# Row maxima of attention on the whole TensorE array, with loads in portions

**Trace summary.** One profiled execution on the slowest core, in us unless ns is written; L12 is line 12 of the kernel. 1 busy time (PEld: TensorE's weight loads), 2 busy tenths in 40 slices (PEclk: granted clock), 3 DMA queues, 4 the chain that ended last, 5 costly groups with the idle time before them and its releaser, 6 DMA issues. The chain is left out here.

```text
span 6001.3 us, 130719 instructions
## 1 busy us (share of the span) xinstructions
PE 5741.0 (96%) x44912; PEld 2060.3 (34%) x44912; DVE 5197.2 (87%) x9694; ACT 4037.2 (67%) x4877; POOL 194.9 (3%) x151
## 2 busy tenths in 40 slices
PE   7899999999999999999999999999999999999666
PEld 5333323333333333333333333333333333211344
DVE  4677789999999999999999999999999999700488
ACT  3111117777777777777777777777777777899367
POOL 2000100000000000000000000000000000000221
PEclk8555559999999999999999999999999999999878
DMA  6532140020030020300301203003012000000511
GB/s 166 118 83 64 64 77 11 6 45 5 7 43 6 18 32 6 45 5 7 43 6 19 31 6 44 5 7 43 6 21 28 6 6 4 6 6 6 179 53 41
DMA packets 193553, 205.97 MB, mean 34 GB/s; under 512 B 57250, under 2 KB 171365, under 8 KB 192869
## 3 DMA queue, kind: packets, MB, share of 16 engines
q1 hardware_dynamic: 189352, 188.15, 15.1%
q10 hardware_dynamic: 3584, 9.64, 0.5%
HBM read 117.87 MB, written 79.23 MB: 33 GB/s over the span
## 5 line engine op out<-in xcount | busy, mean ns | idle before, releaser
L820 ACT ACTIVATE P<-st_ps 128x896 f32<-128x896 f32 x4200 | 3624.0, 915 | 1088.4 <-PE st_ps L724 1082.9
L846 DVE TENSOR_REDUCE tile_max<-s_ps 128x1 f32<-128x448 f32 x7700 | 4266.1, 618 | 88.6 <-PE s_ps L719 34.9
L724 PE MATMUL st_ps<-A,B 64*128 64x448 bf16 x16800 | 2322.3, 350 | 18.2 <-issue 3.1
L719 PE MATMUL s_ps<-B,A 63*128 63x448 bf16 x7700 | 2103.0, 360 | 24.1 <-DVE tile_max L846 16.9
L733 PE MATMUL o_ps<-P,V 128*17 128x448 f32 x16800 | 1986.0, 545 | 0.9 <-ACT P L820 0.9
L719 PEld LDWEIGHTS s_ps<-B,A 63*128 63x128 bf16 x7700 | 546.9, 93 | 2097.3 <-DVE tile_max L846 1856.5
L724 PEld LDWEIGHTS st_ps<-A,B 64*128 64x128 bf16 x16800 | 937.3, 95 | 631.4 <-ACT P L820 251.1
L471 DVE TENSOR_REDUCE tile_max<-s_ps 128x1 f32<-128x448 f32 x700 | 404.2, 619 | 192.8 <-PE s_ps L339 190.4
L733 PEld LDWEIGHTS o_ps<-P,V 128*17 128x17 f32 x16800 | 279.0, 95 | 463.5 <-issue 433.3
L1072 DVE RECIPROCAL rec<-c_ps 112x48 f32<-112x48 f32 x28 | 12.4, 442 | 399.9 <-PE c_ps L1015 396.7
L533 ACT CAST parts<-qk_ps 128x448 bf16<-128x448 f32 x84 | 44.7, 532 | 333.7 <-PE qk_ps L362 333.7
(11 more groups left out here) (122 smaller groups left out, 1709.2 us busy)
## 6 DMA issues: line engine op xcount, KB each, us to landing
qk_scratch<-parts SPq DMA_DIRECT2D x84, 336.0 KB, 2.2
A<-qk_scratch SPq DMA_DIRECT2D x288, 98.0 KB, 6.5
B<-qk_scratch SPq DMA_DIRECT2D x288, 98.0 KB, 7.4
ctx_scratch<-ctx_sb SPq DMA_DIRECT2D x84, 224.0 KB, 2.0
cx<-ctx_scratch SPq DMA_DIRECT2D x28, 672.0 KB, 5.4
v_scratch<-v_sb SPq DMA_DIRECT2D x28, 357.0 KB, 4.1
V<-v_scratch SPq DMA_DIRECT2D x12, 816.0 KB, 13.6
pe_sb<-in_pe SPq DMA_DIRECT2D x28, 336.0 KB, 4.7
```

What stands on the lines that cost most here:

```text
L719: nc.tensor.matmul(s_ps[:, (first_bank[g] + t) % SB, 0:TILE], A[g][at, r, 0, k * CHUNK:(k + 1) * CHUNK], B[g][at, r, 0, m * TILE:(m + 1) * ...
L724: return nc.tensor.matmul(st_ps[:, r, e, 0:TILE], B[g][at, r, s, k * CHUNK:(k + 1) * CHUNK], A[g][at, r, s, it * TILE:(it + 1) * TILE], st ...
L820: nc.scalar.activation(P[:, (g + step) % PB, r, :, :], st_ps[:, r, :, 0:TILE], ACT.Exp).then_inc(p_done, 1)
L846: nc.vector.reduce_max(tile_max[:, e, r, k, m:m + 1], s_ps[:, (first_bank[g] + t) % SB, 0:TILE], axis=AX.X).then_inc(s_read, 1)
```

**Timings so far.**

| what | value |
|---|---|
| time, median of 3 runs | 6011.49 us (6010.83 to 6012.86) |
| the profiled execution's own time | 6003.04 us |
| its span in the profile | 6001.3 us |
| mean granted TensorE clock | 0.921 |
| TensorE (PE) busy | 5741.0 us, 96% |
| VectorE (DVE) busy | 5197.2 us, 87% |
| ScalarE (ACT) busy | 4037.2 us, 67% |
| GpSimd (POOL) busy | 194.9 us, 3% |

**Reference program.**

```python
h = tokens(x) + positions                              # [4, 3136, 192]
n = layernorm(h)
q, k, v = (split_heads(n @ W.T + b) for W, b in ...)   # 12 heads of 16
scores = q @ k.T / sqrt(16) + chebyshev_bias(alphas)   # order 5, by (key - query) position
h = h + merge_heads(softmax(scores) @ v)
h = h + ffn(layernorm(h))                              # 192 -> 768 -> 192, quantised
```

**Change tried.**

- The first pass's queries also go into a buffer Z of their own with one 128-row array for each `e`; GpSimd sets it to zero at the start, and only the rows of head `e` are filled. A maxima matmul takes Z[:, r, e] and all 128 rows of B[0], instead of rows `e * 64` to `e * 64 + 62` of A[0] and B[0].
- The bias functions are made for two tiles of tokens in each of units 0 to 3 instead of one tile in each of units 0 to 6, and stored after unit 3.
- The loads that the maxima need come in portions: bias rows after unit 5, one of three products of queries and keys after each of units 7, 8 and 9. Maxima begin at unit 10 instead of 9 (`FROM`). The other loads into A and B come in portions too, after units 12 to 23.

```diff
-    FROM = TILES + 2
+    FROM = TILES + 3
...
+        Z = sb("Z", [128, PAIRS, 2, PADDED], BF16)
...
-                if u == TILES - 1:
+                if u == 3:
                     sp.wait_ge(kb_cast, 1)
                     sp.dma_start(kb_d, kb_b).then_inc(consts_out, 16)
                     sp.wait_ge(g_done, TILES)
                     sp.dma_start(g_d.rearrange("s r t -> r s t"), g_parts).then_inc(consts_out, 16)
-                if u == TILES:
-                    batch_stored(qk_out, QK_TILES)
-                    for n in range(len(PARTS[0])):
-                        load_qk(sp, A[0], B[0], qk_d, 0, 0, n, slice(0, TILES), scores_in)
+                if u == 5:
                     sp.wait_ge(consts_out, 32)
+                    sp.wait_ge(z_cleared, 1)
+                    load_bias_queries(sp, Z, lambda e: e, lambda e: e * HALF_ROWS + QK_ROWS, g_d, 0, 0, scores_in)
+                    load_bias_keys(sp, B[0], kb_d, range(1), scores_in)
+                if TILES <= u < TILES + 3:
+                    n = u - TILES
+                    if n == 0:
+                        batch_stored(qk_out, QK_TILES)
+                    load_product(sp, Z, lambda e: e, qk_d, PARTS[0][n][0], 0, 0, n, slice(0, TILES), scores_in)
+                    load_keys(sp, B[0], qk_d, 0, 0, n, slice(0, TILES), scores_in)
...
                 def slot(j):
                     for t in slot_tiles(u, j):
                         k, r, m, e = of_tile(t)
-                        at = slice(e * HALF_ROWS, e * HALF_ROWS + MAX_ROWS)
                         pe_.wait_ge(s_read, t + 1)
-                        nc.tensor.matmul(s_ps[:, t % 2, 0:TILE], A[0][at, r, 0, k * CHUNK:(k + 1) * CHUNK],
-                                         B[0][at, r, 0, m * TILE:(m + 1) * TILE], start=True, stop=True).then_inc(s_full, 1)
+                        nc.tensor.matmul(s_ps[:, t % 2, 0:TILE], Z[:, r, e, k * CHUNK:(k + 1) * CHUNK],
+                                         B[0][:, r, 0, m * TILE:(m + 1) * TILE], start=True, stop=True).then_inc(s_full, 1)
 
                 if u == FROM:
                     pe_.wait_ge(const_copied, 2 * GROUPS)
-                    pe_.wait_ge(cleared, 4)
-                    pe_.wait_ge(scores_in, QK_LOADS // SETS)
-                    pe_.wait_ge(bias0_in, BIAS_LOADS)
+                    pe_.wait_ge(scores_in, QK_LOADS // SETS + 16 * 2 * len(BIAS_ROWS[0]) + BIAS_KEY_LOADS // SETS)
...
         def _(pool):
+            nc.gpsimd.memset(Z[:].rearrange("p r e t -> p (r e t)").bitcast(FP32), 0.0).then_inc(z_cleared, 1)
```

More of the change, by code:

```diff
@@ L72, in hold, with load_bias_queries, load_bias @@
     eng.sem_inc(passed, 1)
-def load_bias(eng, A, B, g_d, kb_d, g, loaded):
+def load_bias_queries(eng, t, at, rows, g_d, g, s, loaded):
     of_group = slice(g * GROUP, (g + 1) * GROUP)
     for e in range(2):
[L79 to L85, removed]
+        row = rows(e)
+        for pa, _, a0, n in BIAS_ROWS[s]:
+            eng.dma_start(t[row:row + n, :, at(e), 0:TOKENS],
+                          g_d[pa, :, :].rearrange("(a h) t -> a h t", h=HEADS)[a0:a0 + n, of_group, :]
+                          .rearrange("a (r e) t -> e a r t", e=2)[e]).then_inc(loaded, 16)
+            row += n
+def load_bias(eng, A, g_d, g, sets, loaded):
+    of_group = slice(g * GROUP, (g + 1) * GROUP)
+    for s in sets:
+        load_bias_queries(eng, A, lambda e: s, lambda e: e * HALF_ROWS + QK_ROWS, g_d, g, s, loaded)
+        for e in range(2):
             at, p0, p1 = CONST_ROWS[s]
@@ L89, in load_bias, with load_bias_keys @@
                           g_d[p0:p1, of_group, :].rearrange("p (r e) t -> e p r t", e=2)[e]).then_inc(loaded, 16)
+def load_bias_keys(eng, B, kb_d, sets, loaded):
+    for s in sets:
+        for e in range(2):
             for r in range(PAIRS):
@@ L92, in load_bias, with load_product, load_queries, load_keys @@
                               kb_d[s * KEY_ROWS:(s + 1) * KEY_ROWS, :]).then_inc(loaded, 16)
[L95 to L107, removed]
+BIAS_LOADS = 16 * 2 * (sum(len(r) for r in BIAS_ROWS) + SETS)
+BIAS_KEY_LOADS = 16 * 2 * SETS * PAIRS
+def load_product(eng, t, at, qk_d, part, base, g, n, units, loaded):
+    m, lo = divmod(base + g * GROUP * HEAD_DIM, 128)
+    for r in range(PAIRS):
+        for e in range(2):
+            row, to = lo + (2 * r + e) * HEAD_DIM, e * HALF_ROWS + n * HEAD_DIM
+            eng.dma_start(t[to:to + HEAD_DIM, r, at(e), 0:TOKENS].rearrange("d (u t) -> d u t", t=TILE),
+                          qk_d[units, row:row + HEAD_DIM, m, part, :].rearrange("u d t -> d u t")).then_inc(loaded, 16)
+def load_queries(eng, A, qk_d, g, s, n, units, loaded):
+    load_product(eng, A, lambda e: s, qk_d, PARTS[s][n][0], 0, g, n, units, loaded)
+def load_keys(eng, B, qk_d, g, s, n, units, loaded):
+    load_product(eng, B, lambda e: s, qk_d, PARTS[s][n][1], HIDDEN, g, n, units, loaded)
 N_PRODUCTS = SETS * len(PARTS[0])
@@ L185, in token_phase @@
         v_out = [[sem(f"t_v_out{c}{p}") for p in range(2)] for c in range(2)]
-        cleared, scores_in, bias0_in, rest_in = sem("t_cleared"), sem("t_scores_in"), sem("t_bias0_in"), sem("t_rest_in")
+        cleared, z_cleared, scores_in, rest_in = sem("t_cleared"), sem("t_z_cleared"), sem("t_scores_in"), sem("t_rest_in")
         const_ready, const_zero, const_copied = (sem("t_" + n) for n in ("const_ready", "const_zero", "const_copied"))
@@ L202, in of_tile, with bias_tiles @@
             return (*divmod(j, PAIRS), m, e)
+        BIAS_UNITS = -(-TILES // 2)
+        def bias_tiles(u):
+            return range(2 * u, min(2 * u + 2, TILES)) if u < BIAS_UNITS else range(0)
         def stored(sems, u, each):
@@ L259, in _ @@
                     sp.dma_start(g_d.rearrange("s r t -> r s t"), g_parts).then_inc(consts_out, 16)
-                if u == TILES:
-                    batch_stored(qk_out, QK_TILES)
-                    for n in range(len(PARTS[0])):
-                        load_qk(sp, A[0], B[0], qk_d, 0, 0, n, slice(0, TILES), scores_in)
+                if u == 5:
                     sp.wait_ge(consts_out, 32)
-                    sp.wait_ge(const_ready, 1)
-                    load_bias(sp, A[0], B[0], g_d, kb_d, 0, bias0_in)
@@ new lines, in _ @@
+                if u == TILES + 5:
+                    load_bias_keys(sp, B[0], kb_d, range(1, SETS), rest_in)
+                    load_bias(sp, A[0], g_d, 0, range(SETS), rest_in)
+                if u == TILES + 6:
+                    sp.wait_ge(const_ready, 1)
+                    load_bias_keys(sp, B[1], kb_d, range(SETS), rest_in)
+                    load_bias(sp, A[1], g_d, 1, range(SETS), rest_in)
+                if TILES + 7 <= u < TILES + 10:
+                    n = u - TILES - 7
+                    load_queries(sp, A[0], qk_d, 0, 0, n, slice(0, TILES), rest_in)
+                    load_queries(sp, A[0], qk_d, 0, 1, n, slice(0, TILES), rest_in)
+                    load_keys(sp, B[0], qk_d, 0, 1, n, slice(0, TILES), rest_in)
@@ L277, in _ @@
+                if TILES + 10 <= u < TILES + 16:
+                    k, n = divmod(u - TILES - 10, 3)
+                    load_queries(sp, A[1], qk_d, 1, k, n, slice(0, TILES), rest_in)
+                    load_keys(sp, B[1], qk_d, 1, k, n, slice(0, TILES), rest_in)
+                if u == TILES + 16:
                     batch_stored(v_out, 1)
@@ L282, in _ @@
                 sp.wait_ge(*stored(v_out, u, 1))
-            sp.wait_ge(rest_in, QK_LOADS // SETS * (2 * SETS - 1) + BIAS_LOADS + 32)
+            sp.wait_ge(rest_in, QK_LOADS * 7 // 4 + 2 * BIAS_LOADS + BIAS_KEY_LOADS * 3 // 2 + 32)
         @block.tensor
@@ L297, in front, with bias @@
                 slot(3)
-            def bias(t):
-                if t < TILES:
+            def bias(u):
+                for t in bias_tiles(u):
                     at_least(pe_, g_left, t - 1)
@@ L304, in bias @@
                                      start=True, stop=True).then_inc(g_ready, 1)
-                elif t == TILES:
+                if u == BIAS_UNITS:
                     pe_.wait_ge(g_left, TILES)
@@ L557, in body @@
                     nc.scalar.copy(kb_b, kb_f).then_inc(kb_cast, 1)
-                if u < TILES:
-                    bias_hi(u)
+                for t in bias_tiles(u):
+                    bias_hi(t)
                 split_hi(u, 0)
@@ L566, in body @@
                 split_mid(u, 1)
-                if u < TILES:
-                    bias_mid(u)
+                for t in bias_tiles(u):
+                    bias_mid(t)
                 split_mid(u, 2)
@@ L587, in _ @@
                                             ALU.subtract).then_inc(lo_done, 1)
[L588 to L591, removed]
+                    for t in bias_tiles(u) if m == 1 else ():
+                        pool.wait_ge(g_mid, t + 1)
+                        nc.gpsimd.tensor_tensor(g_parts[:, LO, t * TILE:(t + 1) * TILE], g_rest[:, t % 2, :],
```

(9 more changed lines are left out.)

**Estimate beforehand.** TensorE at its lower clock was taken to bound the maxima stretch, then VectorE at some 530 us. Maxima ending 142 us earlier, less 17 for low clock, takes 125 from 6011: 5886 us, range 5852 to 5995.

**Outcome.** New time over old: 0.9738, so faster.

| what | before | after |
|---|---|---|
| median | 6012.17 us (4 runs) | 5852.07 us (5848.81 to 5866.12, 4 runs) |
| ratio | | 0.9738, 95% interval 0.9721 to 0.9755 |
| profiled execution | 6003.04 us | 5853.61 us |
| mean granted TensorE clock | 0.921 | 0.966 |

The account below looks back on a forecast made before the run.

Parts of the forecast that it names:

- TensorE at its lower level set the pace before: Token phase with maxima, 166 to 832 us: TensorE busy 656 of 666 us at clock 0.51, VectorE only 506.
- The clock goes to its upper level: Maxima stretch: with every matmul filling the rows, the clock rises from 0.51, leaving TensorE about 328 us of work.
- VectorE then binds, at some 530 us: Maxima stretch: VectorE sets the pace with 506 us less 6 for a moved body, some 530 with idle time.
- 17 us off the gain for stretches at the lower clock: Maxima stretch: 17 us taken off the 142 us gain for stretches where the clock is still low.
- The maxima begin near 160 us: Before the maxima: load wait shrinks from 31 to about 10 us, one more 14 us body; start 160, not 166.
- The sum: 125 us gained: Whole kernel: maxima end near 690 instead of 832, 142 us less, minus 17; later phases keep their work.
- If the clock stays low, 5988 us, or about 6080 if the pairs also lose their overlap and keep their gap: Maxima stretch: clock 0.5, pairs at 0.8 us gain 23 us; or 350 pairs lose 0.26 each, 92 us; slower 0.11.

**Why the prediction was right in its direction and short in its size.**

The measured outcome: feeding all 128 rows in the maxima matmuls took TensorE's granted clock in their stretch from 0.51 to 0.91, and the stretch from 666 us, which TensorE set, to 502 us, which VectorE sets with 484 us of work. Five kernels show the cause:

| maxima matmuls (the first four with loads in portions) | clock | stretch, us | kernel, us |
|---|---|---|---|
| 128 rows, zero-padded | 0.91 | 502 | 5852 |
| 65 rows, the array to itself | 0.50 | 604 | 5949 |
| 63 rows, pairs side by side | 0.50 | 645 | 5992 |
| 63 rows, both on the same half | 0.50 | 715 | 6054 |
| 128 rows, loads in long sequences | 0.90 | 537 | 5877 |

The kernels with 65 rows and with both maxima on one half ran once each; what they show of the clock is read from their traces.

- *TensorE at its lower level set the pace before.* Right: with the halves put back the clock was 0.50, TensorE was busy for 643 of 645 us, and VectorE for 498.
- *The clock goes to its upper level.* Right, and with its cause shown. A lack of work is not the cause: with 65 rows TensorE was busy for 597 of 604 us and stayed at 0.50. The Trainium skill, page "TensorE: Matmul & The Clock Gate", section "What's actually happening", says that the clock is set by how busy TensorE has been recently. By the records' busy share alone this case does not bear that out: 99% busy with 65 rows stayed at the lower level, and 82% busy (414 of 502 us) with 128 rows had 0.91. The rows that a matmul feeds count here, even where half of the stationary operand is zeros. What lies between 65 and 128 rows was not tried. Nor do few rows lower the clock in every mix: before the change, from 1000 to 1400 us in the attention phase, 706 matmuls of 63 rows and 1412 of 64 ran beside 1408 of 128 rows at a clock of 1.00.
- *VectorE then binds, at some 530 us.* Right in mechanism, 28 us too long. Both terms were too large: VectorE's work in the stretch was 484 us, not 500, and what the window leaves for its idle time is 18 us, not 30. The reductions' busy time itself fell from 404 to 391 us, as their records overlap more (their mean length is 616 ns, against 619).
- *17 us off the gain for stretches at the lower clock.* This term failed. The clock was below its upper level at times (0.91 on average), and TensorE was busy for 414 us by its records, not for 328 as reckoned; but with VectorE as the limit TensorE had slack, and the stretch was only 18 us longer than VectorE's work.
- *The maxima begin near 160 us.* Missed: they began at 172. The wait for the last portion was 9.7 us, as forecast at 10. But the ten bodies ahead ended near 161 us, where 147 was reckoned (nine bodies before ended at 133, and one more was taken at 14): the bias functions, two tiles to a unit, lengthened the early bodies (the sixth unit's first matmul started at 71.8 us, before at 64.0), and the bias rows' loads after unit 5 held up a unit's input by 5.4 us, after which TensorE's granted clock was 0.61 on average from 120 to 130 us. TensorE's timeline of the changed kernel:

```profile
117.85 0.49 PE L367 MATMUL v_ps<-wv_sb,xt 65*112 65x192 f32 x2
123.69 2.90 PE L330 MATMUL tok_xt_ps<-wt_sb,pat_sb 65*112 65x192 f32 x8 [5.35 <-DMA pe_sb<-in_pe]
126.39 1.70 PE L395 MATMUL qk_ps<-xt,wqk_sb 128*128 128x448 f32 x2
```

- *The sum: 125 us gained.* The maxima ended at 674 us instead of 690 as forecast: 28 us less in the stretch, 12 us more before it. With the 17 us that did not have to be taken off, 125 becomes about 158; 160 were measured. The forecast was 5886 us, with a range from 5852 to 5995. The measured 5852.07 lies inside by 0.07 us, and two of the four executions lie below the range (5850.52 and 5848.81): that the median is inside is luck.
- *If the clock stays low, 5988 us, or about 6080 if the pairs also lose their overlap and keep their gap.* The change did not end there, but both cases were made: halves side by side took 5992 us, and halves in sequence, with pairs at 1.16 us, took 6054. That gap goes with the change between half-array and whole-array matmuls, not with the change of data type: at 65 rows, where no half-array form is left, a pair between the same fp32 steps costs 0.75 us.

What the two parts are worth: the whole-array form alone gave a ratio of 0.9779, the portions alone 0.9972; their product, 0.975, lies within the measured interval (0.9721 to 0.9755). By the times, portions are worth 17 us (11 to 23) while TensorE has the limit and about 25 us (some 10 to 39) when VectorE has it, so that the two values may be the same. In the trace of the whole-array form without portions a sequence of 68 loads held up a unit's input: TensorE stood for 21.5 us, and VectorE, which sets the pace there, stood too. A sequence of 48 loads in the kernel before cost 3 us; how much of the difference comes from the 20 loads more is not shown.

**What to carry to other kernels.**

Where a stretch shows TensorE busy throughout and its clock at 0.5, look at how many rows its matmuls feed: padding 63-row matmuls with zeros to 128 rows took the clock to 0.91 here, and at the same clock two whole-array matmuls of 65 rows cost no more than two halves side by side (0.75 and 0.79 us). It is a thing to try and not a rule, as 63- and 64-row matmuls also ran at 1.00 in the attention phase. First see which engine is next in line: here VectorE's 506 us of work in a 666 us stretch told where the gain would end, and the stretch came down to 502. And issue long load sequences in portions between the loads that feed the pipeline: a sequence that holds up a unit's input stops the engine that sets the pace too.

**What was not expected of the hardware.**

- TensorE at 99% busy on the records (597 of 604 us) stayed at the lower of its two levels for 604 us on end with 65-row maxima matmuls between its fp32 steps of 65 to 128 rows.
- Two half-array matmuls side by side saved nothing in this mix, even at the same clock. At their best they stream together within 0.49 us, where two on the same half take 0.86, but beside an fp32 product step on the whole array a pair cost 0.79 us, and two 65-row matmuls in sequence only 0.75. 0.79 less 0.49 leaves 0.3 us of gap for each pair between whole-array steps, and without a half-array form there is none. Beside shorter steps many pairs did not run together and took longer, 0.88 us in the case shown by the half-array kernel's timeline (303.74 to 304.62), the gap not counted. The Trainium skill, page "TensorEngine Tiling (Array Packing)", section "Key Properties", says that different tiles can execute in parallel and that a change of tiling mode drains TensorE. The traces agree with the first (0.49 us against 0.86), and the gap of 0.3 us fits the second, though no record names what fills it.
